# Experts' weights in 2.8 KB rows, their first piece split by VectorE, all row pieces issued by SyncE

## The chip, the cores and the metric

One NeuronCore of one Trainium2 chip. The metric is the device time of the kernel in microseconds, the median of several executions. The kernel before takes 1493.05 us.

## What is computed

One decoder layer on x of 4 x 512 tokens with 512 features, all in fp32: latent attention with 16 heads, a cross mixing with a context, and a feed-forward stage with 8 experts of width 352, of which each token takes 2, and a shared expert of width 704. What matters here is the last:

```python
gates = jax.nn.softmax(xf @ router_w.T, axis=-1)
topv, topi = lax.top_k(gates, 2)
masked = zeros.at[rows, topi].set(topv);  masked /= masked.sum(-1) + EPS
for each expert e:
    routed += (_silu(xf @ wg_e) * (xf @ wu_e)) @ wd_e * masked[:, e]
shared = _silu(xf @ sg) * (xf @ su) @ sd
return x + routed + shared
```

## The kernel before

The kernel is one block in which each engine has a program written out by hand, and all order between them is by semaphores. Every fp32 matmul is done as three fp32r matmuls (`mm3`, lines 307 to 309) on a high and a low part of both operands; so each operand is *split*: a copy rounded to fp32r is the high part, and a subtraction gives the low part.

The attention stage takes about the first 950 us, the mixing some 50 more, and the feed-forward stage the last 500. This last stage runs in *units*. A unit is one tile of 128 token rows through one half of the shared expert or one routed expert. There are 16 units of the shared expert's first half, then the tiles of the 8 experts (36 here, each expert has at least 3), then 16 units of the shared expert's second half, in which each token's two routed results are gathered and added (`picked`). `units` (from line 517) gives the order to all engines, which run it through the function `unit` that each of them has.

What the engines do in unit n:

- TensorE transposes `hid` of unit n-1 (L1624), multiplies `xT` with the gate and up weights (24 matmuls of 352 columns), and multiplies `hidT` of unit n-1 with the down weights (9 of 512 columns).
- ScalarE copies `hidT` high (`hid_part`), takes the silu, copies `xT` high for unit n+1 (`x_part`), and copies the result `y_out` out of PSUM and stores it (`take_routed`).
- DVE splits `hidT` (`hid_low`, L1065), turns the rows of unit n+1 in blocks of 32x32 (`x_turn`, L1343, which waits for the DMA of `rows`), multiplies `hid` (L1354) and splits `xT` (`x_low`, L1348).
- SP loads the rows of unit n+2 into `rows` as soon as `x_turn` has read those of n+1. There is one such buffer. A load of routed rows is four pieces of 32 partitions with 512 B runs (`load_group`, L554). SP issues two of the pieces and ScalarE, behind its `x_part`, the other two; near the end SP issues all four.

The weights of an expert are one buffer `ew_raw` (gate and up, 4 blocks of 704 columns, then down, 3 blocks of 512) and a doubled split buffer `ew`. GpSimd loads `ew_raw` (`load_expert`, L750 and L753) as soon as the last expert's pieces have been split. The split goes by four `PIECES`: 1408, 1408, 1024 and 512 columns. In the second unit of each expert (`split=e + 2`) ScalarE makes the high parts of the first three ahead of its silu, and the fourth at the end of the unit, behind `y_out`. DVE subtracts the first piece and GpSimd the other three (`expert_low`, L1243 and L782). The kernel's own layout of the gate and up weights in DRAM gives each partition one run of 11,264 B.

Of the kernel before, what the change touches and what calls it, by code (L numbers as in the profile page):

```python
# [64 lines left out]
def decoder_kernel(nc, x, proj_w, proj_b, heads_w, uq_b, uv_b, o_b, ctx_t, qk_w, qk_b,  # L65
                   router_w, gate_up_w, down_w, out):
    xv = x.rearrange("(t p) d -> p t d", p=P)
    ov = out.rearrange("(t p) d -> p t d", p=P)
    sorted_dram = nc.dram_tensor("sorted_rows", [((LAPS - 1) * FILL + 4) * P, D], F32, kind="Internal").ap()
    routed_dram = sorted_dram  # L70
# [4 lines left out]
    with ExitStack() as life:  # L75
# [442 lines left out]
        def units(eng, begin, unit, end, router):  # L518

            begin()
            for n in range(1, ROUTER_STEPS + 1):
                router.get(n, none)()
                unit(n, 0, 0, "shared", n, "shared", n - 1, split=1 if n == ROUTER_STEPS else None)
            with eng.Fori(ROUTER_STEPS + 1, TT) as n:
                unit(n, 0, 0, "shared", n, "shared", n - 1)
            eng.wait_ge(slots_ready, 1)  # L530

            def expert(e, before, final=False):
                start = first_unit(eng, e, others=1)
                unit(start, (e + 1) % 2, e % 2, "routed", None, before, TT - 1, opens=e + 1, ahead=True)
                stop = first_unit(eng, e + 1)
                unit(start + 1, (e + 1) % 2, (e + 1) % 2, "routed", None, "routed", None, split=e + 2, ahead=not final)
                with eng.Fori(start + 2, stop) as n:
                    unit(n, (e + 1) % 2, (e + 1) % 2, "routed", None, "routed", None, ahead=not final)

            expert(0, "shared")  # L540
            with eng.Fori(1, E - 1) as e:
                expert(e, "routed")
            expert(E - 1, "routed", final=True)
            start = first_unit(eng, E)
            unit(start, (NE - 1) % 2, NE % 2, "combined", 0, "routed", None, opens=NE - 1)
            with eng.Fori(1, TT - 1) as t:
                unit(start + t, (NE - 1) % 2, (NE - 1) % 2, "combined", t, "combined", t - 1)
            unit(start + (TT - 1), (NE - 1) % 2, (NE - 1) % 2, "combined", TT - 1, "combined", TT - 2, more=False)
            end(start + TT)
# [19 lines left out]
        def _(sp):  # L569
# [17 lines left out]
            sp.dma_start(ob_sum[0:1, :], o_b).then_inc(ob_loaded, 16)  # L587
            for n in range(4):
                sp.dma_start(sorted_dram[(FILL * (LAPS - 1) + n) * P:(FILL * (LAPS - 1) + n + 1) * P, :], zero_rows[:]).then_inc(zeroed, 16)
            sp.wait_ge(fold_split, 2)  # L590
# [67 lines left out]

            def load_sorted(n, groups):
                sp.wait_ge(x_turned, n)  # L660
                sp.sem_inc(rows_loading, 1)
                for a in groups:
                    load_group(sp, n, a)
# [10 lines left out]
            sp.wait_ge(scattered, 16 * 2 * TT)  # L674
            alone = first_unit(sp, E - 1, others=1) + 3
            stop = first_unit(sp, E)
            load_sorted(TT, range(G))
            load_sorted(TT + 1, range(G))
            with sp.Fori(TT + 2, alone) as n:
                load_sorted(n, range(G - 2))  # L680
            with sp.Fori(alone, stop) as n:
                load_sorted(n, range(G))
            load_dealt(stop, 0)
# [6 lines left out]
        def _(pool):  # L690
# [56 lines left out]
            def load_expert(pos):  # L747

                hold(pool, ew_split, 2 * pos)
                pool.dma_start(ew_raw[:, 0:KD * 2 * EH], gate_up_w[pos]).then_inc(ew_loaded, 16)  # L750
                for k in range(KH):
# [47 lines left out]
            pool.wait_ge(slots_ready, 1)  # L799
            pool.wait_ge(zeroed, 16 * (FILL * (LAPS - 1) + 4))  # L800
            pool.wait_ge(norm4_ready, TT)
# [29 lines left out]
        def _(act):  # L831
# [170 lines left out]

            def unit(n, slot, last_slot, stage, tile, last_stage, last_tile, opens=None, split=None, more=True, ahead=False):
                hid_part(n - 1)
                if split is not None:
                    act.wait_ge(y_ready, n - 1)
                    expert_high(split, PIECES[:3])
                silu(n)
                if more:
                    x_part(n + 1)  # L1010
                if ahead:
                    for a in range(G - 2, G):
                        load_group(act, n + 2, a)
                if last_stage == "routed":
# [12 lines left out]
        def _(dve):  # L1027
# [202 lines left out]
            def center4(b, s):  # L1230
# [7 lines left out]
                   center4, none)  # L1238

            def expert_low(pos):  # L1240
                dve.wait_ge(ew_high, 4 * pos + len(low_pieces(pos, "vector")))
# [142 lines left out]

            def unit(n, slot, last_slot, stage, tile, last_stage, last_tile, opens=None, split=None, more=True, ahead=False):
                hid_low(n - 1)
# [7 lines left out]
                if split is not None:  # L1394
                    expert_low(split)

# [8 lines left out]
        def _(pe):  # L1405
# [234 lines left out]

            def unit(n, slot, last_slot, stage, tile, last_stage, last_tile, opens=None, split=None, more=True, ahead=False):
                turn_hid(n - 1)
# [64 lines left out]
```

## Time and profile before

| | |
|---|---|
| median of 3 runs | 1493.05 us (1489.17 to 1494.84) |
| the profiled execution | 1498.65 us, its span 1497.0 us, granted clock 0.964 |
| TensorE matmul busy | 1362.1 us, 91% of the span |
| TensorE weight loads busy | 1122.4 us, 75% |
| DVE | 939.2 us, 63% |
| ScalarE | 664.3 us, 44% |
| GpSimd | 746.4 us, 50% |
| weights' loads | 10 of 1408 KB, 20 of 256 KB and 10 of 192 KB, issued by GpSimd |
| pieces of `rows` in the routed units | 80 issued by SP, 64 by ScalarE, 64 KB each |

The busy shares are of the whole span, and stages differ. What an engine waits for in one stage is read from the waits, the timeline and the windows of that stage. In the rows further down PE is TensorE's matmuls, PEld its weight loads, DVE is VectorE, ACT ScalarE, POOL GpSimd and SP SyncE; an engine's name with a q is its sequencer. The DMA queue q0 is that of GpSimd, q1 that of SP and q10 that of ScalarE.

### The profile page before, as it was taken

What the parts mean: (1) busy time and instruction counts of PE and PEld (TensorE: products, weight loads), DVE (VectorE), ACT (ScalarE), POOL (GpSimd) and SP (SyncE); (2) the same over time, 40 slices, a digit from 0 to 9 for tenths busy, and PEclk for the clock granted to TensorE, in tenths of its full rate; (3) what the DMA queues carried; (4) which work ended last, traced back from release to release, by engine and by line L of the source; (5) the groups of instructions that cost most, each with busy time, mean ns of one, the idle gap of its engine ahead of it and who ended that gap; (6) DMA issues with size and microseconds to landing.
All of it is one profiled execution on the core that took longest, in us unless ns stands there. A gap on an engine that the chain in (4) does not pass through costs nothing.

```text
span 1497.0 us, 23827 instructions
## 1 busy us (share of the span) xinstructions
PE 1362.1 (91%) x6406; PEld 1122.4 (75%) x6407; DVE 939.2 (63%) x1701; ACT 664.3 (44%) x1426; POOL 746.4 (50%) x792
## 2 busy tenths in 40 slices
PE   4978989999999998999999877988999999989996
PEld 3756768778677776877877566777998888879885
DVE  5636767777777776767777658657553334334664
ACT  2335655555554655546556334423223444434221
POOL 1116768777777777867777611030722223322332
PEclk9998999999999999999999989988999999999998
DMA  5237867777777777776774300351633434442453
GB/s 200 101 118 224 245 188 233 222 204 228 207 216 228 201 225 205 220 228 195 226 202 134 97 14 1 64 179 42 249 111 123 134 130 133 160 152 85 153 152 118
DMA packets 145186, 245.03 MB, mean 164 GB/s; under 512 B 35089, under 2 KB 61713, under 8 KB 143730
## 3 DMA queue, kind: packets, MB, share of 16 engines
q1 hardware_dynamic: 88034, 106.39, 23.9%
q0 software_dynamic: 30272, 106.59, 23.0%
q10 hardware_dynamic: 26832, 31.48, 7.0%
q8 instruction: 22, 0.36, 0.1%
q14 instruction: 26, 0.21, 0.0%
HBM read 128.88 MB, written 48.37 MB: 118 GB/s over the span
## 4 chain that ended last, share of the span: by engine, by line
PE 29%; DMA 8%; DVE 6%; ACT 4%; issue 4%; POOL 3%; ACTq 1%; DVEq 0%; POOLq 0%; SPq 0%
PE bank L307 9%; PE bank L308 8%; PE bank L309 8%; DMA rows<-sorted_rows 4%; DMA picked<-sorted_rows,choice_row 4%; POOL pT L721 1%; PE bank L1624 1%; DVE xn L1050 1%; ACT probs L944 1%; DVE stats L1037 1%; DVE xnT L1065 1%; POOL picked L823 1%; PE bank L1582 1%; ACT probs L833 1%; ACT ew L833 0%
## 5 line engine op out<-in xcount | busy, mean ns | idle before, releaser
L721 POOL TENSOR_TENSOR pT<-block_t,pT 128x512 fp32r<-128x512 f32 x256 | 328.2, 1292 | 122.6 <-ACT pT L833 121.8
L887 ACT ACTIVATE probs<-bank,negmax 128x512 f32<-128x512 f32 x256 | 175.9, 687 | 324.4 <-DVE negmax L1135 275.0
L1123 DVE STREAM_TRANSPOSE block_t<-regroup 128x512 f32<-128x512 f32 x256 | 178.9, 699 | 33.5 <-DMA regroup<-probs 33.5
L307 PE MATMUL bank<-ew,xT 128*128 128x352 f32 (+1 forms) x544 | 187.3, 344 | 3.2 <-DVE xT L1348 3.0
L308 PE MATMUL bank<-ew,xT 128*128 128x352 f32 (+1 forms) x544 | 180.5, 332 | 0.0
L309 PE MATMUL bank<-ew,xT 128*128 128x352 f32 (+1 forms) x544 | 180.3, 331 | 0.0
L1135 DVE TENSOR_REDUCE negmax<-bank 128x1 f32<-128x512 f32 x256 | 173.5, 678 | 10.0 <-PE bank L309 9.2
L782 POOL TENSOR_TENSOR ew<-ew_raw,ew 128x1408 f32 (+5 forms) x29 | 65.5, 2281 | 193.4 <-ACT ew L833 193.4
L833 ACT ACTIVATE pT<-block_t 128x512 fp32r<-128x512 f32 x256 | 158.6, 621 | 0.9 <-DVE block_t L1123 0.7
L498 POOL DMA_DIRECT2D regroup<-probs x256 | 127.1, 503 | 29.8 <-ACT probs L887 25.4
L307 PE MATMUL bank<-ckvT,qT 128*128 128x512 f32 x256 | 107.5, 420 | 35.2 <-ACT probs L887 23.3
L1154 DVE TENSOR_TENSOR resid<-resid,bank 128x512 f32<-128x512 f32 x128 | 85.6, 669 | 51.8 <-PE bank L309 51.7
L1068 DVE SCALAR_TENSOR_TENSOR qT<-bank,qb_now,qT 128x512 fp32r<-128x512 f32 x64 | 48.1, 751 | 106.9 <-ACT qT L905 106.9
L307 PE MATMUL bank<-pT,ckv 128*128 128x512 f32 x256 | 109.4, 427 | 2.7 <-POOL pT L721 2.7
L307 PEld LDWEIGHTS bank<-ew,xT 128*128 128x128 f32 x544 | 107.1, 197 | 6.2 <-issue 3.1
L743 POOL TENSOR_TENSOR mixT<-mix_f,mixT 128x512 fp32r<-128x512 f32 x64 | 82.6, 1290 | 58.1 <-ACT mixT L833 58.0
L307 PE MATMUL bank<-n_sb,mixT 128*128 (+1 forms) x256 | 105.4, 412 | 2.3 <-POOL mixT L743 2.3
L308 PEld LDWEIGHTS bank<-ew,xT 128*128 128x128 f32 x544 | 107.5, 198 | 0.0
L309 PEld LDWEIGHTS bank<-ew,xT 128*128 128x128 f32 x544 | 106.8, 196 | 0.0
L309 PE MATMUL bank<-n_sb,mixT 128*128 (+1 forms) x256 | 102.8, 401 | 0.0
L308 PE MATMUL bank<-n_sb,mixT 128*128 (+1 forms) x256 | 102.3, 400 | 0.0
L308 PE MATMUL bank<-pT,ckv 128*128 128x512 f32 x256 | 101.7, 397 | 0.0
(204 smaller groups left out, 3088.0 us busy)
## 6 DMA issues: line engine op xcount, KB each, us to landing
cqT<-cq_latents POOLq DMA_DIRECT2D x30, 1536.0 KB, 9.5
regroup<-probs SPq DMA_DIRECT2D x512, 64.0 KB, 3.1
regroup<-probs ACTq DMA_DIRECT2D x256, 64.0 KB, 3.2
regroup<-probs POOLq DMA_DIRECT2D x256, 64.0 KB, 2.7
inv_row<-inverse_sums SPq DMA_DIRECT2D x64, 256.0 KB, 3.8
sorted_rows<-zero_rows SPq DMA_DIRECT2D x60, 256.0 KB, 6.8
ew_raw<-gate_up_w POOLq DMA_DIRECT2D x10, 1408.0 KB, 6.5
sorted_rows<-y_out ACTq DMA_DIRECT2D x36, 256.0 KB, 2.1
```

The source lines that it names most:

```text
L307: pe.matmul(acc, lhs[1], rhs[0], start=first, stop=False)
L308: pe.matmul(acc, lhs[0], rhs[1], start=False, stop=False)
L309: return pe.matmul(acc, lhs[0], rhs[0], start=False, stop=final)
L498: eng.dma_start(regroup[32 * a:32 * a + 32, slot, g], probs[32 * g:32 * g + 32, slot, a]).then_inc(done[slot], 16)
L721: pool.tensor_tensor(pT[:, 1, j, :], block_t[:, j], f32(pT[:, 0, j, :]), ALU.subtract).then_inc(pt_low, 1)
L743: pool.tensor_tensor(mixT[:, x // 2 % 2, x % 2, 1, :], mix_f[:], f32(mixT[:, x // 2 % 2, x % 2, 0, :]), ALU.subtract).then_inc(mixT_low, 1)
L782: op = pool.tensor_tensor(ew[0:rws, pos % 2, 1, c0:c1], ew_raw[0:rws, c0:c1], f32(ew[0:rws, pos % 2, 0, c0:c1]), ALU.subtract)
L833: return act.activation(dst, src, ACT.Copy, scale=scale)
L887: act.activation(probs[:, (u + 1) % 2, :, s, :], bank[s % 2][:].rearrange("p (a k) -> p a k", a=G), ACT.Exp, bias=negmax[:, n % 8:n % 8 + ...
L1123: dve.transpose(block_t[:, j].rearrange("p (b r) -> p b r", r=32), regroup[:, w % 2].rearrange("p g t (j k) -> p (g t) j k", j=QT)[:, :, j ...
L1135: dve.tensor_reduce(negmax[:, n % 8:n % 8 + 1], bank[s % 2][:], AX.X, ALU.max, negate=True).then_inc(negmax_ready, 1)
L1154: dve.tensor_tensor(resid[:, t, :], resid[:, t, :], bank[6 + m % 2][:], ALU.add).then_inc(out_added, 1)
```

## The change

Three things are changed. The gate and up weights are laid out in DRAM as 4 planes of 128 rows of 2,816 B, and `load_expert` reads them with one DMA in that form; the buffer in SBUF is the same. The first piece of an expert's weights is split by DVE alone (`expert_first`): it copies the high part, waits until all four high parts are there, and subtracts; ScalarE copies only the second and third piece ahead of the silu, and the fourth where it was. For the expert loaded first nothing changes in this. And all four pieces of `rows` are issued by SP in all units. With that the rows past the end of the sorted tiles, which ScalarE read ahead, and the four stores that filled them with zeros are no longer there, and the last expert is an ordinary turn of the loop.

```diff
-    sorted_dram = nc.dram_tensor("sorted_rows", [((LAPS - 1) * FILL + 4) * P, D], F32, kind="Internal").ap()
+    sorted_dram = nc.dram_tensor("sorted_rows", [(LAPS - 1) * FILL * P, D], F32, kind="Internal").ap()
...
-            def expert(e, before, final=False):
+            def expert(e, before):
                 start = first_unit(eng, e, others=1)
-                unit(start, (e + 1) % 2, e % 2, "routed", None, before, TT - 1, opens=e + 1, ahead=True)
+                unit(start, (e + 1) % 2, e % 2, "routed", None, before, TT - 1, opens=e + 1)
                 stop = first_unit(eng, e + 1)
-                unit(start + 1, (e + 1) % 2, (e + 1) % 2, "routed", None, "routed", None, split=e + 2, ahead=not final)
+                unit(start + 1, (e + 1) % 2, (e + 1) % 2, "routed", None, "routed", None, split=e + 2)
...
-            for n in range(4):
-                sp.dma_start(sorted_dram[(FILL * (LAPS - 1) + n) * P:(FILL * (LAPS - 1) + n + 1) * P, :], zero_rows[:]).then_inc(zeroed, 16)
...
-            def load_sorted(n, groups):
+            def load_sorted(n):
                 sp.wait_ge(x_turned, n)
                 sp.sem_inc(rows_loading, 1)
-                for a in groups:
+                for a in range(G):
                     load_group(sp, n, a)
...
-                pool.dma_start(ew_raw[:, 0:KD * 2 * EH], gate_up_w[pos]).then_inc(ew_loaded, 16)
+                pool.dma_start(ew_raw[:, 0:KD * 2 * EH].rearrange("p (k c) -> p k c", k=KD), gate_up_w[pos].rearrange("k p c -> p k c")
+                               ).then_inc(ew_loaded, 16)
...
                 if split is not None:
                     act.wait_ge(y_ready, n - 1)
-                    expert_high(split, PIECES[:3])
+                    expert_high(split, PIECES[1:3])
                 silu(n)
                 if more:
                     x_part(n + 1)
-                if ahead:
-                    for a in range(G - 2, G):
-                        load_group(act, n + 2, a)
...
+            def expert_first(pos):
+
+                rws, c0, c1 = PIECES[0]
+                dve.wait_ge(ew_loaded, 64 * pos + 64)
+                dve.tensor_copy(ew[0:rws, pos % 2, 0, c0:c1], ew_raw[0:rws, c0:c1]).then_inc(ew_high, 1)
+                dve.wait_ge(ew_high, 4 * pos + 4)
+                expert_low(pos)
+
...
                 if split is not None:
-                    expert_low(split)
+                    dve.wait_ge(y_ready, n - 1)
+                    expert_first(split)
...
-        "gate_up_w": gu.reshape(NE, G, KD, 32, 2 * EH).transpose(0, 1, 3, 2, 4).reshape(NE, P, KD * 2 * EH),
+        "gate_up_w": gu.reshape(NE, G, KD, 32, 2 * EH).transpose(0, 2, 1, 3, 4).reshape(NE, KD, P, 2 * EH),
```

## Rows read from the trace of the kernel before

**Rows 1.** Windows: PE, PEld, DVE, ACT, POOL busy us (count), clock, DMA share, GB/s.

```profile
1090.68:1096.91 6.23, 6.23 (x37) 5.79 (x36) 3.12 (x6) 1.50 (x4) 4.12 (x6) 1.00 0.41 151
...
1140.55:1150.09 9.54, 6.39 (x38) 5.66 (x36) 1.75 (x4) 2.12 (x5) 0.00 (x0) 0.99 0.69 241
1150.09:1158.10 8.01, 7.90 (x37) 7.04 (x38) 3.12 (x6) 2.18 (x6) 0.00 (x0) 0.80 0.31 93
...
1180.23:1187.42 7.19, 6.39 (x38) 5.66 (x36) 1.75 (x4) 2.12 (x5) 0.00 (x0) 1.00 0.71 230
1187.42:1194.44 7.02, 6.55 (x36) 5.88 (x37) 3.12 (x6) 2.18 (x6) 0.00 (x0) 1.00 0.29 94
1194.44:1201.72 7.28, 6.41 (x38) 5.69 (x36) 1.91 (x5) 5.66 (x9) 0.00 (x0) 1.00 0.28 90
...
1140.55:1385.51 244.96, 225.95 (x1226) 205.28 (x1225) 93.55 (x177) 99.02 (x198) 61.98 (x47) 0.96 0.40 134
```

**Rows 2.** Waits from 1140 to 1386: us in total, times, longest us.

```profile
PE bank L1624 <- DVE hid L1354: 16.9, 10, 3.2
...
DVE bank L1343 <- DMA rows<-sorted_rows: 25.6, 7, 5.3
```

**Rows 3.** Timeline (start us, us, instruction): a weights' load and two `x_turn`.

```profile
1175.22 0.55 POOL L750 DMA_DIRECT2D ew_raw<-gate_up_w  x1 [0.67 <-POOL ew L782]
...
1176.90 0.71 DVE L1343 STREAM_TRANSPOSE bank<-rows 128x512 f32<-128x512 f32 x1
...
1186.15 0.73 DVE L1343 STREAM_TRANSPOSE bank<-rows 128x512 f32<-128x512 f32 x1 [2.94 <-DMA rows<-sorted_rows]
```

**Rows 4.** DMA queues (packets, MB, share) in 1178.2:1181, in 1182:1183.5, in 360:361.5.

```profile
q0 software_dynamic: 99, 1.12, 98.6%
...
q0 software_dynamic: 121, 0.39, 73.0%
q1 hardware_dynamic: 134, 0.06, 16.0%
q10 hardware_dynamic: 90, 0.05, 11.6%
...
q0 software_dynamic: 100, 0.41, 76.5%
q1 hardware_dynamic: 73, 0.09, 18.9%
```

**Rows 5.** Timeline of ScalarE and DVE: a calm unit's silu, then a splitting unit.

```profile
1144.89 0.46 ACT L981 ACTIVATE silu_g<-bank 128x352 f32<-128x352 f32 x1 [2.02 <-PE bank L309]
...
1197.09 2.64 ACT L833 ACTIVATE ew<-ew_raw 128x1408 f32 x2
...
1199.63 1.05 ACT L833 ACTIVATE ew<-ew_raw 128x1024 f32 x1
...
1200.58 0.45 ACT L981 ACTIVATE silu_g<-bank 128x352 f32<-128x352 f32 x1
...
1201.39 0.60 ACT L833 ACTIVATE y_out<-bank 128x512 f32<-128x512 f32 x1
...
1202.15 1.61 DVE L1243 TENSOR_TENSOR ew<-ew_raw,ew 128x1408 f32 x1
...
1202.68 0.63 ACT L833 ACTIVATE ew<-ew_raw 96x512 f32 x1 [0.69 <-ACT y_out L833]
```

**Rows 6.** Timeline of the first units: DVE's and TensorE's long waits.

```profile
1010.05 0.73 DVE L1343 STREAM_TRANSPOSE bank<-rows 128x512 f32<-128x512 f32 x1 [6.11 <-DMA rows<-ffn_rows]
...
1014.39 0.90 PE L1624 MATMUL bank<-ident,hid 128*128 128x128 f32 x3 [3.56 <-DVE hid L1354]
```

**Rows 7.** Timeline of DVE: two short fp32 copies within SBUF.

```profile
1031.54 0.17 DVE L1300 COPY grid<-grid 128x8 f32<-128x8 f32 x1
...
1032.66 0.19 DVE L1300 COPY grid<-grid 128x64 f32<-128x64 f32 x1
```

**Rows 8.** Timeline of SP: four pieces of one load in the last expert.

```profile
1350.35 1.82 SPq L554 DMA_DIRECT2D rows<-sorted_rows  x4
```

More of the change, by code:

```diff
@@ L530, in units @@
             eng.wait_ge(slots_ready, 1)
-            def expert(e, before, final=False):
+            def expert(e, before):
                 start = first_unit(eng, e, others=1)
-                unit(start, (e + 1) % 2, e % 2, "routed", None, before, TT - 1, opens=e + 1, ahead=True)
+                unit(start, (e + 1) % 2, e % 2, "routed", None, before, TT - 1, opens=e + 1)
                 stop = first_unit(eng, e + 1)
-                unit(start + 1, (e + 1) % 2, (e + 1) % 2, "routed", None, "routed", None, split=e + 2, ahead=not final)
+                unit(start + 1, (e + 1) % 2, (e + 1) % 2, "routed", None, "routed", None, split=e + 2)
                 with eng.Fori(start + 2, stop) as n:
-                    unit(n, (e + 1) % 2, (e + 1) % 2, "routed", None, "routed", None, ahead=not final)
+                    unit(n, (e + 1) % 2, (e + 1) % 2, "routed", None, "routed", None)
             expert(0, "shared")
-            with eng.Fori(1, E - 1) as e:
+            with eng.Fori(1, E) as e:
                 expert(e, "routed")
-            expert(E - 1, "routed", final=True)
             start = first_unit(eng, E)
@@ L674, in _ @@
             sp.wait_ge(scattered, 16 * 2 * TT)
-            alone = first_unit(sp, E - 1, others=1) + 3
             stop = first_unit(sp, E)
[L677 to L682, printed above, removed]
+            load_sorted(TT)
+            with sp.Fori(TT + 1, stop) as n:
+                load_sorted(n)
             load_dealt(stop, 0)
@@ L799, in _ @@
             pool.wait_ge(slots_ready, 1)
-            pool.wait_ge(zeroed, 16 * (FILL * (LAPS - 1) + 4))
+            pool.wait_ge(zeroed, 16 * FILL * (LAPS - 1))
             pool.wait_ge(norm4_ready, TT)
@@ L1001, in begin, with unit @@
                 x_part(1)
-            def unit(n, slot, last_slot, stage, tile, last_stage, last_tile, opens=None, split=None, more=True, ahead=False):
+            def unit(n, slot, last_slot, stage, tile, last_stage, last_tile, opens=None, split=None, more=True):
                 hid_part(n - 1)
@@ L1383, in begin, with unit @@
                 x_low(1)
-            def unit(n, slot, last_slot, stage, tile, last_stage, last_tile, opens=None, split=None, more=True, ahead=False):
+            def unit(n, slot, last_slot, stage, tile, last_stage, last_tile, opens=None, split=None, more=True):
                 hid_low(n - 1)
@@ L1639, in begin, with unit @@
                 gate_up(0, 0)
-            def unit(n, slot, last_slot, stage, tile, last_stage, last_tile, opens=None, split=None, more=True, ahead=False):
+            def unit(n, slot, last_slot, stage, tile, last_stage, last_tile, opens=None, split=None, more=True):
                 turn_hid(n - 1)
```

## The prediction

> **What bounds the kernel now.** I read the windows of one unit each first, then the waits of TensorE, then the timeline at one place. A unit of the feed-forward stage (one tile of 128 rows through one expert) takes 6.23 us when nothing disturbs it, and TensorE is busy for all 6.23 [rows 1]: in the calm part matmuls are the bound. The stretch from 1140.55 to 1385.51 holds 34 units, nearly all of the routed experts' 36: 244.96 us [rows 1], where 34 x 6.23 = 211.8 would do. So 33.1 us are lost, at seven places, one for each expert that is loaded while another is computed. The reader is to see three kinds of loss:
> - *Rows come late.* The unit at 1140.55 takes 9.54 and the one at 1180.23 takes 7.19 [rows 1]. DVE waits seven times, 25.6 us in all, for the DMA that brings `rows` [rows 2].
> - *ScalarE is busy.* The unit at 1194.44 (7.28) [rows 1] holds the copies of an expert's weights ahead of the silu [rows 5].
> - *A clock drop afterwards.* The unit at 1150.09 takes 8.01 at a granted clock of 0.80, though TensorE is busy 7.90 of it [rows 1]: a stretch at 1.2 instead of 2.4 GHz after an idle TensorE. The mean clock of the whole stretch is 0.96, so about 0.04 x 245 = 9.8 us are lost there.
>
> TensorE's waits for `hid` in that stretch are 16.9 us [rows 2]; with the clock's 9.8 most of the 33.1 are named. The rest are short gaps.
>
> **How a row load comes late.** At 1175.22 GpSimd issues the next expert's weights. At 1176.90 DVE turns a tile and so frees `rows` for the next load, and the next turn starts only at 1186.15, 9.25 us later instead of 6.23 [rows 3]. TensorE lost 0.96 us in that unit and 0.79 in the next [rows 1], so a turn may come about 1.3 us late for nothing; at the first place (DVE idle 5.3, unit 3.31 too long) it is 2.0. From 1178.2 to 1181 only the weights' queue moves: 99 packets, 1.12 MB, no packet of SP's or ACT's queue, although pieces of `rows` were issued on both. From 1182 to 1183.5, when the 4 KB packets of `down_w` run, all three queues move side by side: 121, 134 and 90 packets [rows 4]. So a queue of 11 KB rows kept the small packets out, and smaller packets didn't. The attention stage says the same of another load from GpSimd made of 4 KB packets: 100 of them beside 73 of SP's [rows 4].
>
> **Part 1, weights in 2.8 KB rows.** 128 packets of 11,264 B become 512 of 2,816 B. A big one took 0.986 x 2.8 us x 16 engines / 99 = 0.446 us on its engine, so a quarter is 0.112; a 512 B packet took 0.16 x 1.5 x 16 / 134 = 0.029 [rows 4]. One turn of each is 0.141 us. Four pieces of `rows` are 32 packets on each engine, all now in SP's queue, so 32 turns: 4.5 us if every one of them meets a weight packet. The whole load then: 0.25 to the issue, about 0.9 to the first packet, 0.8 behind packets already under way (estimates from the first packets' delay at 1178.2), 4.5 and 0.7 to land, 7.2 us after the turn ends and 7.9 after it starts, against 9.25 to 11.6 before. That is 1.6 us later than 6.23, within or just over the allowance of 1.3 to 2.0. Where the first piece gets out ahead of the weights (four of the seven places), it is 24 turns and 6.8 us: nothing is lost. I take 0.4 us as the mean of what remains at a place; the bounds are 0 (all in time) and the present 16.9 / 7 = 2.4 (nothing changes).
>
> The Trainium skill ("DMA: Bandwidth & Descriptors", section "Queues, rings and completion order") says that a DMA engine goes round its queues packet by packet. The trace contradicts it for the 11 KB rows (no turn in 2.8 us) and agrees for the 4 KB ones; by that rule alone today's stall would not be there and smaller rows would change nothing.
>
> The smaller packets carry the same bytes at the same price per byte (bound above: a packet no cheaper than the 4 KB one, 0.145 us, makes 1.1 us more per load). Issued at 1175.22 [rows 3] and read from 1197.09 on [rows 5], the load, some 9 us long, has 13 us to spare: nothing.
>
> **Part 2, all pieces from SP.** ScalarE's queue loses two issues per unit, SP's gains two. Today ACT issues its two only after silu and `x_part`, about 1 us after SP's. SP can issue four in 1.82 us [rows 8], so the last leaves at about the same time. The last expert already does it like this without a wait. Cost and gain nothing by themselves; but in one queue the 32 packets take 32 turns instead of 16, which part 1 has already counted (16 turns would be 2.3 us cheaper). What stands behind them on SP is only the next load. The four stores of zeros that go (1 MB, 10 to 20 us after the start) lie behind SP's first loads and ahead of none that TensorE waits for: 0.
>
> **Part 3, the split.** Ahead of the silu stand three copies, 2.64 us for two and 1.05, so the silu starts at 1200.58, 6.1 us into the unit, where a calm unit has it at 4.3 (1144.89 after 1140.55) [rows 5]. TensorE's unit was 1.05 too long and the next 0.35: 1.4 us. Without one copy of 1.32 it starts at about 4.9 and `hid` is ready before TensorE asks. What is late next is `x_low` (0.3 us).
>
> DVE gets a copy of 128x1408 and then waits for ScalarE's last piece, which comes after `y_out` (1201.39, piece at 1202.68 and 0.63 long [rows 5]). Behind that wait on DVE are the subtraction (1.61), `hid_low` and `x_turn` of the next unit; TensorE waits for the first, and the next row load for the second. The copy costs between 0.5 us (128x64 and 128x8 differ by 0.02 us, 0.36 ns an element) [rows 7] and 1.6 (as the subtraction [rows 5]). I take 1.5. The chain from the start of the unit's transposes: `x_low` ends at 6.7, copy to 8.2, ScalarE's piece to 8.4, subtraction to 10.1, `hid_low` to 10.8, where TensorE wants it at 10.55: 0.3 us. So a split costs 0.3 + 0.3 = 0.6 us instead of 1.4, bounds 0 and 1.5.
>
> The Trainium skill ("VectorE: DVE Perf Modes", section "The perf-mode tier table (the rule you actually need)") gives an fp32 `tensor_copy` within SBUF twice the rate; 1,408 elements would then be about 0.8 us (estimate) and the last 0.3 us would go, 2 us in all. No row here has this copy writing fp32r.
>
> **Part 4, the first unit.** At 1002.2 an expert's weights are issued just ahead of the second tile's rows. DVE gets them at 1010.05 after 6.11 us of idling, the gates' softmax and the table load follow, and TensorE waits 3.56 us until 1014.39 [rows 6]. The load becomes 8 turns of about 0.2 us (estimate: 2 KB beside 2.8 KB at the rates above) and lands some 3 us earlier; the silu is then held by the gate matmuls (end near 1010.8), so 2.4 us are gained (0 to 3). The split that comes in the fourth shared unit adds DVE's copy where DVE is already late: 0.5 lost.
>
> **The sum.** Lost before at the seven places 33.1. Lost after: 7 x 0.6 split, 7 x 0.4 rows, one drop of the clock (1.7, for 3.4 us at half speed): 8.7. Gain 24.4, plus 2.4, minus 0.5: 26.3 us. The profiled execution took 1498.65 us (span 1497.0 and 1.65 around it), so 1472.3; it lies 5.6 above the median of 1493.05, and for the median I take the same 26: 1467.
>
> **The rivals.**
> - *A, the small packets stay locked out.* What keeps them out is the bytes or the DMA as a whole, not the size of its packets. For it: nothing of SP's queue moved while `gate_up_w` ran. Against it: the 4 KB load of the attention stage [rows 4]. Then only the splits' 3 x 0.8, the clock drop behind one of them (1.9), some 0.4 at the other four places and an earlier end for pieces that SP now issues at once (about 0.5 x 7) remain: 2.4 + 1.9 + 1.6 + 3.5 = 9 us, 1484.
> - *B, slower: one queue and many turns.* All 32 packets stand in line behind one weight packet each. From 0.21 us a turn on (9.25 less 2.65, over 32) a load is as late as today; at 0.30 the turn comes 12.2 us after the last, TensorE idles 4.3 and loses 1.7 of clock at each place: 42 us against 33.1, less 5 for splits, 1497, and with DVE's wait now pushing `x_turn` 1.7 us back after every split, 1501. Against it: 0.141 a turn by the rows. For it: in the attention stage SP got 73 turns to 100.
> - *C, all goes.* No row late, DVE's copy at the cheap end, no clock drop: 33 + 2.4 gained, 1458.
> - *The change doesn't do what it says:* adjacent rows are merged into larger packets again; that is A.
>
> **How the numbers follow.** Forecast, with C as its far end (1458 to 1476): 0.67. Between it and A, where about half of the row stalls stay: 0.07. A (1481 to 1489): 0.17. B (1497 to 1505): 0.09. The range leaves out B and the edges of C and A: 1459 to 1486. Half a per cent, about what a measurement of this kernel can tell from no change, is 7.5 us, so faster is below 1485.6 and slower above 1500.5. Faster: 0.67 + 0.07 + 0.06 of A = 0.80. Same: 0.11 of A and 0.02 of B = 0.13. Slower: 0.07 of B.
>
> **What would show it.** Right: in the routed stretch DVE's wait for `rows` falls from 25.6 to under 5 us, SP's packets run beside the weights' in the first 3 us of a load, the units' clock is 1.00, the split's unit is under 6.9 us, the stretch takes about 220. Wrong: windows in which the weights' queue moves alone; DVE waiting for ScalarE's last piece with TensorE idle before its down matmuls by over 1 us; the shared stage unchanged.

## The result, and the profile after

The kernel after takes 1486.24 us (median of 21 runs, 1481.32 to 1491.05), the kernel before beside it 1494.84 us (21 runs). The ratio is 0.9943, with an interval from 0.9932 to 0.9955: 8.6 us faster, where 26 had been forecast. Its profiled execution has a span of 1489.3 us against 1497.0.

Windows of single units after, with the columns of [rows 1]: the first two places' pairs, a splitting unit, the fifth place, and the 34 units together.

```profile
1141.30:1148.43 7.13, 6.39 (x37) 5.66 (x36) 1.75 (x4) 2.11 (x5) 0.76 (x2) 1.00 0.94 339
1148.43:1155.46 7.03, 6.56 (x36) 5.88 (x37) 2.99 (x6) 2.29 (x6) 0.00 (x0) 1.00 0.26 82
1161.70:1168.48 6.78, 6.50 (x37) 5.77 (x36) 4.83 (x8) 2.72 (x6) 4.31 (x1) 1.00 0.20 67
1174.72:1182.22 7.50, 6.39 (x38) 5.66 (x36) 1.75 (x4) 2.12 (x5) 0.74 (x2) 1.00 0.94 331
1182.22:1190.92 8.70, 8.12 (x37) 7.43 (x37) 3.12 (x6) 2.18 (x6) 0.00 (x0) 0.80 0.29 91
...
1271.35:1280.91 9.56, 6.40 (x37) 5.66 (x36) 1.75 (x4) 2.11 (x6) 0.73 (x2) 1.00 0.73 264
...
1141.30:1376.33 235.03, 220.87 (x1225) 199.90 (x1224) 98.72 (x184) 91.30 (x191) 74.62 (x49) 0.99 0.42 141
```

The stretch takes 235.03 us against 244.96 [rows 1]: 9.9 us gained, of which the stage behind it gives 1.5 back (113.0 us against 111.5), and the stretch begins 0.8 us later than before. That begin moves by up to 12 us between the profiled runs of all kernels here, so the stretch is the steadier measure. What is left above 34 x 6.23 is 23.2 us: seven splits of 0.55 to 0.57 (such as the unit of 6.78), and 19.1 at the seven loads. The clock is at its lower level in two units only, as in the one of 8.70 us. Waits from 1140 to 1386, as [rows 2]:

```profile
DVE bank L1342 <- DMA rows<-sorted_rows: 23.4, 10, 4.5
...
DVE ew L1242 <- ACT ew L827: 11.2, 7, 1.8
...
PE bank L1624 <- DVE hid L1353: 9.4, 7, 3.2
```

VectorE waits for rows almost as long as before (25.6 us in 7 waits). The forecast wanted under 5. The timeline of the second load shows why: SP issues the third and the fourth piece of the rows 0.37 and 0.87 us behind the weights' load, and VectorE then waits 3.19 us, as it did 2.94 in [rows 3]. By the records of single packets the third piece is through 2.6 us after its issue and the fourth after 6.3, so the wait is for the fourth.

```profile
1171.46 0.71 DVE L1342 STREAM_TRANSPOSE bank<-rows 128x512 f32<-128x512 f32 x1
...
1173.08 0.79 POOL L743 DMA_DIRECT2D ew_raw<-gate_up_w  x1 [0.69 <-POOL ew L776]
...
1173.45 0.32 SPq L553 DMA_DIRECT2D rows<-sorted_rows  x1
...
1173.95 0.32 SPq L553 DMA_DIRECT2D rows<-sorted_rows  x1
...
1180.95 0.73 DVE L1342 STREAM_TRANSPOSE bank<-rows 128x512 f32<-128x512 f32 x1 [3.19 <-DMA rows<-sorted_rows]
```

DMA queues in 1175.5:1177 (packets, MB, share), as [rows 4]:

```profile
q0 software_dynamic: 96, 0.54, 94.3%
q1 hardware_dynamic: 6, 0.00, 0.5%
```

The weights' packets are 0.54 MB / 96 = 5.6 KB: two rows of 2,816 B come out as one packet. SP's queue nearly stands still beside them, as it did beside 11 KB packets.

The splitting unit, as [rows 5]:

```profile
1161.77 0.88 DVE L1235 CAST ew<-ew_raw 128x1408 f32 x1
...
1163.22 0.63 ACT L827 ACTIVATE ew<-ew_raw 96x512 f32 x1 [0.64 <-ACT y_out L827]
...
1164.08 1.63 DVE L1242 TENSOR_TENSOR ew<-ew_raw,ew 128x1408 f32 x1 [1.43 <-ACT ew L827]
...
1164.17 8.22 POOL L776 TENSOR_TENSOR ew<-ew_raw,ew 128x1408 f32 x3 [22.11 <-ACT ew L827]
```

VectorE's copy takes 0.88 us, then it waits 1.43 us for ScalarE's last piece. GpSimd waits for the same piece, so that both subtract at once, and GpSimd's three subtractions take 8.22 us. In the trace of before they took 6.77 to 6.85, and its next load followed 0.7 us behind them too. This is the line that matters most below.

First unit [rows 6]: VectorE's wait for its rows is 4.32 us instead of 6.11.

The fifth place, with the unit of 9.56 us, has something of its own. SP needs 2.78 us for its four issues there, where it needed 1.81 at the second load; the third issue alone takes 1.29 us instead of 0.32. It starts within 0.1 us of a 16 KB packet of a further queue, q8. SP's timeline, and that queue in 1269:1272.5:

```profile
1269.07 2.78 SPq L553 DMA_DIRECT2D rows<-sorted_rows  x4
...
q8 instruction: 1, 0.02, 1.7%
```

The third piece stands 0.37 us behind the load here too, but its first packet leaves after 4.8 us instead of 1.0, and the place costs 5.5 us where the other six cost 1.7 to 3.7. The profiled runs of e5, e9, e12 and e15 below have such a *long issue* at one place each (1.26 to 1.57 us), beside a packet of q8 as well; in those of before, e6 and e8 one falls where no load starts. That the packet causes it is not shown.

### The profile page after: what moved, and what is told of

The parts are those of the page before. It is cut to its first block, busy times and chain, and to the rows that moved or that the text cites. A ratio compares the mean times of both kernels' runs of the same rounds, so it can differ in the third digit from the quotient of the medians.

```text
span 1489.3 us, 23887 instructions
## 1 busy us (share of the span) xinstructions
PE 1358.3 (91%) x6406; PEld 1116.7 (75%) x6407; DVE 945.7 (64%) x1710; ACT 654.2 (44%) x1417; POOL 759.2 (51%) x792
## 3 DMA queue, kind: packets, MB, share of 16 engines
q0 software_dynamic: 31552, 106.59, 23.2%
## 4 chain that ended last, share of the span: by engine, by line
PE 23%; DMA 8%; DVE 6%; issue 5%; ACT 5%; POOL 4%; ACTq 1%; SPq 1%; DVEq 0%; POOLq 0%
PE bank L307 7%; PE bank L309 7%; PE bank L308 7%; DMA picked<-sorted_rows,choice_row 4%; DMA rows<-sorted_rows 3%; PE bank L1582 1%; POOL pT L714 1%; ACTq L498 1%; POOL picked L817 1%; ACT probs L938 1%; DVE stats L1028 1%; DVE xn L1041 1%; ACT y_out L827 1%; ACT pT L827 1%; DVE bank L1342 1%
## 5 line engine op out<-in xcount | busy, mean ns | idle before, releaser
L307 PE MATMUL bank<-ew,xT 128*128 128x352 f32 (+1 forms) x544 | 183.5, 337 | 2.9 <-DVE xT L1347 2.8
L309 PE MATMUL bank<-ew,xT 128*128 128x352 f32 (+1 forms) x544 | 177.5, 326 | 0.0
L308 PE MATMUL bank<-ew,xT 128*128 128x352 f32 (+1 forms) x544 | 177.3, 326 | 0.0
L776 POOL TENSOR_TENSOR ew<-ew_raw,ew 128x1408 f32 (+5 forms) x29 | 76.5, 2663 | 172.5 <-ACT ew L827 172.4
L307 PE MATMUL bank<-ckvT,qT 128*128 128x512 f32 x256 | 107.5, 420 | 35.7 <-ACT probs L881 23.8
L307 PE MATMUL bank<-pT,ckv 128*128 128x512 f32 x256 | 109.0, 426 | 3.1 <-POOL pT L714 3.1
L307 PEld LDWEIGHTS bank<-ew,xT 128*128 128x128 f32 x544 | 104.3, 192 | 4.9 <-DVE xT L1347 2.6
L308 PEld LDWEIGHTS bank<-ew,xT 128*128 128x128 f32 x544 | 104.5, 192 | 0.0
L309 PEld LDWEIGHTS bank<-ew,xT 128*128 128x128 f32 x544 | 104.1, 191 | 0.0
L308 PE MATMUL bank<-ckvT,qT 128*128 128x512 f32 x256 | 102.0, 398 | 0.0
```

Of the source, the lines that this page charges most:

```text
L307: pe.matmul(acc, lhs[1], rhs[0], start=first, stop=False)
L308: pe.matmul(acc, lhs[0], rhs[1], start=False, stop=False)
L309: return pe.matmul(acc, lhs[0], rhs[0], start=False, stop=final)
L776: op = pool.tensor_tensor(ew[0:rws, pos % 2, 1, c0:c1], ew_raw[0:rws, c0:c1], f32(ew[0:rws, pos % 2, 0, c0:c1]), ALU.subtract)
```

## The experiments

Eighteen kernels, each timed beside the kernel before; compare ratios rather than times. Where a difference of two medians and the difference of their ratios part by a microsecond or more, both are given. A *place* is one of the seven loads. The *position* of a piece is its issue less the issue of the load of `gate_up_w`, both read from the timeline; *first* and *last packet* are read from the records of single packets.

| run | edit | us | ratio [interval] | 34 units |
|---|---|---|---|---|
| e1 | rows of 2.8 KB alone | 1496.4 | 1.0009 [0.9993, 1.0025] | 241.82 |
| e2 | split alone | 1484.3 | 0.9922 [0.9898, 0.9945] | 234.87 |
| e3 | all pieces by SP alone | 1494.9 | 1.0006 [0.9982, 1.0030] | 245.86 |
| e13 | split and SP | 1501.4 | 1.0053 [1.0033, 1.0072] | 248.51 |
| e14 | rows and split | 1480.5 | 0.9912 [0.9896, 0.9927] | 227.29 |
| e4 | after, no loads | 1475.2 | 0.9857 [0.9827, 0.9886] | 217.25 |
| e5 | after, VectorE's own semaphore | 1504.8 | 1.0053 [1.0033, 1.0073] | 255.51 |
| e6 | after, weights issued by SP | 1477.6 | 0.9870 [0.9850, 0.9890] | 221.79 |
| e7 | after, load in three bursts | 1493.7 | 0.9988 [0.9970, 1.0006] | 241.42 |
| e8 | e5 and e6 | 1475.8 | 0.9865 [0.9851, 0.9879] | 221.83 |
| e9 | e5, load 0.8 us later | 1479.9 | 0.9906 [0.9878, 0.9934] | 231.70 |
| e10 | e5, load 1.7 us later | 1480.7 | 0.9922 [0.9891, 0.9952] | 225.57 |
| e11 | before, e9's delay | 1495.6 | 1.0011 [0.9993, 1.0029] | 243.92 |
| e12 | e9 with 11 KB rows | 1499.4 | 1.0026 [1.0008, 1.0043] | 249.09 |
| e15 | e10 with 11 KB rows | 1479.4 | 0.9895 [0.9870, 0.9920] | 231.30 |
| e16 | after with rows of 1,408 B | 1473.5 | 0.9877 [0.9849, 0.9906] | 228.99 |
| e17 | e14 with rows of 1,408 B | 1476.4 | 0.9852 [0.9827, 0.9878] | 227.92 |
| e18 | e13, load 0.1 us later | 1498.8 | 1.0015 [0.9997, 1.0033] | 245.29 |

**The parts one by one.** e1, e2 and e3 are the parts of the shown diff, each alone in the kernel before.

> The kernel before with the new layout of the gate and up weights alone. In the profile of the changed kernel the weights' packets are 5,632 B (two rows of 2,816 B joined), and for about 2 us after a load begins no packet of SP's queue moves, where it was 3.5 us before with 11,264 B packets. Theory 1, other queues are kept out while about 8 packets per engine of GpSimd's queue go: the packets here are 5,632 B, the still stretch is again about 2 us, DVE's wait for rows falls from 25.6 to about 16 us, and the time falls by 4 to 7 us. Theory 2, the still stretch depends on the way the pieces of rows are issued and not on the packets: it is 3.5 us again and the time is that of before within 2 us.

> The kernel before with the new split alone. My prediction counted 0.8 us at each of seven places, 5.6 us; in the changed kernel the unit behind a split was 0.56 us too long where it was 1.4, and the drops of the clock fell from six to two. Theory 1, the split's effect is its own: -4 to -8 us. Theory 2, units are paced by the late rows, so a shorter split only waits elsewhere: within 2 us of before.

> The kernel before with all pieces of rows issued by SP alone. Theory 1, SP's first three pieces leave ahead of the weights' load and only the fourth is caught, but it then waits as long as any: within 2 us of before, with new short waits of DVE in the units behind a late one because four issues take 1.8 us. Theory 2, the earlier issue is what took away the clock drops: -4 us or more.

The split alone gives the whole gain, 11 us where 4 to 8 had been expected; the rows, the forecast's large term, give nothing alone. In e1 VectorE still waits 24.0 us for them, so its theory 1 is refuted. e3 fits its theory 1.

**How much the loads cost.** e4 drops the loads of the experts from the third on (they compute with old weights); e6 lets SP issue them, behind the row pieces in its own queue.

```diff
-                load_expert(pos)
+                hold(pool, ew_split, 2 * pos)
+                pool.sem_inc(ew_more, 64)
```

> The changed kernel without the weights' loads of positions 2 to 9 (the buffer keeps the weights loaded earlier, so these experts compute with wrong weights; all splits, waits and matmuls stay). Theory 1, the collision of a weights' load with the load of rows is what is left at the seven places: DVE's wait for rows falls from 23.4 to under 3 us, the routed stretch from 235 to about 216, and the time is about 19 us below the changed kernel's, 28 below before. Theory 2, the row loads are late by themselves (four issues on one queue): the waits stay above 10 us and the gain is under 8 us.

```diff
+                with sp.Fori(begin + 2, behind + 2) as n:
+                    load_sorted(n)
+                load_expert(sp, e + 2)
```

> The changed kernel with the weights of positions 2 to 9 loaded by SP, behind the four pieces of rows of the unit in which the buffer comes free, so in SP's own queue and in its order (2.8 KB rows as before). Theory 1, a piece of rows is late because it is issued while a load is under way (about 3.8 us to its first packet instead of 1.0, with 11,264 B and 5,632 B packets alike); here the next pieces are issued 6.2 us later, when the load is nearly through: DVE's wait for rows falls from 23.4 to under 6 us, and the time to 1470 to 1475. Theory 2, it is the sharing of the engines that makes rows late, in whatever order: the waits stay over 15 us, and the time within 4 us of 1486.

Without loads the stretch is 217.25 us, so after's seven cost 17.8 us there. The time fell by less, 11 us (13 by the ratios) where 19 had been expected: in the profiled run the stretch begins 3.1 us later than after's and what follows takes 0.9 us longer. In e6 the rows' waits are 0.4 us in all, and its time lies 2.6 us above the range given. What is late next is the store of `y_out`, seven times, which now runs beside the load: ScalarE at one place of e6,

```profile
1153.86 0.60 ACT L847 ACTIVATE y_out<-bank 128x512 f32<-128x512 f32 x1 [2.90 <-DMA sorted_rows<-y_out]
```

**VectorE's wait, taken away.** e5 gives VectorE a semaphore of its own for its copy, so that it needn't wait for ScalarE's last piece.

```diff
-                dve.tensor_copy(...).then_inc(ew_high, 1)
-                dve.wait_ge(ew_high, 4 * pos + 4)
+                dve.tensor_copy(...).then_inc(first_high, 1)
+                dve.wait_ge(first_high, pos)
```

> The changed kernel, with a semaphore of its own between DVE's copy and its subtraction, so that DVE no longer waits for ScalarE's last piece (11.2 us in seven waits in the changed kernel) and the next unit's hid_low and x_turn no longer stand behind that wait. Theory 1, this wait is what is left of the split (0.56 us in the unit behind each): the excess of these units goes to under 0.1 us, -4 us against the changed kernel (1482). Theory 2, the subtraction itself is too long for the place, wherever it starts: no change within 1 us.

It was to be a little faster, and is 18.6 us slower than after (16 by the ratios), slower than before. The split costs nothing now (0.01 us above 6.23), but GpSimd subtracts alone, in 6.92 us, and the load comes 0.8 us earlier against the turn of the rows. One place of e5, and its two units:

```profile
1164.46 6.92 POOL L777 TENSOR_TENSOR ew<-ew_raw,ew 128x1408 f32 x3 [27.42 <-ACT ew L828]
...
1171.20 0.71 DVE L1344 STREAM_TRANSPOSE bank<-rows 128x512 f32<-128x512 f32 x1
...
1172.07 0.79 POOL L744 DMA_DIRECT2D ew_raw<-gate_up_w  x1 [0.69 <-POOL ew L777]
```

```profile
1174.46:1183.71 9.25, 6.39 (x37) 5.66 (x36) 1.75 (x4) 2.11 (x6) 0.00 (x0) 0.96 0.74 272
1183.71:1193.14 9.43, 9.21 (x36) 8.35 (x37) 3.22 (x6) 2.08 (x6) 0.00 (x0) 0.68 0.27 83
```

The positions of the four pieces are about +0.1, +0.6, +1.1 and +1.6 us at six places (the seventh has the long issue), against -0.65, -0.15, +0.35 and +0.85 after. Three are late instead of one, the next turn comes 11.0 to 11.6 us after the last (13.3 once) instead of 9.2 to 9.8 (11.6 once), and the clock falls at all seven places instead of two. e8 is e5 with SP's loads, where the load can't overtake a piece:

> Both of the last changes that touch different losses: DVE's own semaphore and the weights on SP's queue. If both theories 1 hold and the two are independent: 4 us below the kernel with the weights on SP alone, 1466 to 1471, routed stretch about 213 to 216 us (34 x 6.23 = 211.8). If the later start of GpSimd's subtraction or of the load matters, less than the sum.

It is level with e6 (0.9865 against 0.9870), where 4 us less had been expected. So with the order held the own semaphore costs nothing and brings nothing that can be measured; alone it gives the longest stretch of all. e7 cuts the load of `gate_up_w` in three, each waited for, so that a piece finds a hole.

```diff
+                for k in range(0, KD, 2):
+                    pool.dma_start(ew_raw[:, o:o + 4 * EH]..., gate_up_w[pos, k:k + 2]...).then_inc(ew_loaded, 16)
+                    pool.wait_ge(ew_loaded, 80 * pos + 16 * (k // 2 + 1))
```

> The changed kernel with GpSimd's load in three bursts: planes 0 and 1 of gate and up (704 KB), wait until landed, planes 2 and 3, wait, then the down weights. Theory 1, a piece issued during a load waits for what is queued in front at that moment, so a burst of 704 KB (1.8 us on the engines) lets it in after at most 2 us: first packet after 2 to 2.5 us instead of 3.1 to 4.3, DVE's wait for rows falls from 23.4 to 8 to 14 us, -5 to -9 us against the changed kernel. Theory 2, the delay to the first packet is the same for any load under way: 3.4 us or more again, the waits stay over 20 us and the time within 3 us.

The rows' waits fall to 6.9 us, but the whole load takes some 17 us and experts of four tiles wait for it, so that e7 is 7 us slower than after, where 5 to 9 us less had been expected:

```profile
1248.11 2.32 ACT L830 ACTIVATE ew<-ew_raw 128x1408 f32 x2 [6.95 <-DMA ew_raw<-down_w]
```

**Moving the load by itself.** Up to here I held that only the load's moment counts and the rows' length doesn't. e9 and e10 delay e5's load by writes of zeros on GpSimd (e10 writes all of `picked`), e11 does so in the kernel before, e12 is e9 with 11 KB rows.

```diff
+                hold(pool, ew_split, 2 * pos)
+                pool.sem_inc(paused, 1)
+                pool.memset(picked[:, 0], 0.0)
+                pool.memset(zero_rows[:], 0.0)
                 load_expert(pos)
```

> The kernel after with VectorE's own semaphore (as e5), and ahead of every weights' load in the loop two writes of zeros by GpSimd into scratch (128x1024 and 128x512, some 1.6 us by the 0.52 us of a 128x512 write in the traces). The rows are still asked for before the load by 1.4, 0.9 and 0.4 us and the last piece with it. Theory 'order at the load's start': the place's first unit loses its wait of 5 us, the next unit's pieces are then asked for some 4 us into the load and may be late by 1 to 2 us: stretch 220 to 230 us against 255.5 of e5, 1474 to 1484 us. Rival 'e5 was slow because VectorE's work meets GpSimd's or SP's work at that moment, not because of the load's start': 1503 to 1507. Rival 'the load takes from the rows what it takes wherever it stands': 1500 to 1506 too, with the wait moved to the place's second unit (5 us there).

> As e9 with writes of 128x2048 and 128x512, some 2.6 us. All four pieces are asked for at least 1 us before the load; the next unit's are asked for 3 us into it. Theory 'order at the load's start': as e9 or better, 1472 to 1482. Theory 'the load's first 7 us are the bad ones, whichever unit meets them': the second unit of each place waits 2 to 3.5 us, stretch 232 to 240, 1486 to 1493, so worse than e9.

> The kernel before with e9's two writes ahead of the load alone, nothing of the change in it. Theory 'the change worked only through the moment at which the load starts': five of seven loads start 0.9 us after the turn of the rows in the kernel before and the pieces 0.1 to 1.4 us after them; now the pieces go 1.4 to 0.2 us ahead. Stretch 226 to 234 against 244.96, 1476 to 1486 us, as fast as the change or faster. Rival 'the gain is the split's own time and the rest is noise of the loads': 1493 to 1497.

> As e9 with the weights' rows of the kernel before (11,264 B each). Theory 'the length of the packets is of no account': within 3 us of e9. The prediction's own theory (rows of 2.8 KB let small packets through) asks for e9 faster by 5 us or more, since one or two pieces still meet the load at each place.

The delay gives e5 back 25 us (22 by the ratios), so the moment does count. It was 0.8 us in e9, not 1.6: the writes take less than their sum, and 0.7 us ahead of the issue overlap with them. e10 (+1.7) has all four pieces ahead, the unit behind the load takes 6.23 us at all seven places, the clock never falls, and the second unit of the place takes 1.4 to 2.0 too long: ScalarE waits there 2.76 to 3.40 us for the store of `y_out`, as in e6. One place of e9 goes against the order of issues: at the fourth, SP's long issue falls on the second piece, which stands at -0.26 and yet gets its first packet out only after 5.3 us; the place costs 6.8 us. But e12 refutes that the length is of no account: at the same positions as e9 (third piece +0.2 to +0.4) it is 19.5 us slower (18 by the ratios). e11 gains nothing, where 8 to 18 us had been expected: four of seven places end at positions of +0.2 to +1.4, which are as bad as before's; the other three, at e2's positions, lose 1.3 to 1.8 us less than before's. The second place in e9, then in e12:

```profile
1165.47:1172.94 7.47, 6.39 (x37) 5.66 (x36) 1.75 (x4) 2.11 (x5) 0.85 (x2) 1.00 0.95 331
1172.94:1180.10 7.16, 6.56 (x37) 5.87 (x37) 3.13 (x6) 2.19 (x6) 0.00 (x0) 1.00 0.27 87
```

```profile
1170.36:1179.19 8.83, 6.39 (x38) 5.66 (x36) 1.75 (x4) 2.12 (x6) 0.56 (x2) 1.00 0.74 281
1179.19:1187.93 8.74, 8.17 (x36) 7.48 (x37) 3.17 (x6) 2.07 (x6) 0.00 (x0) 0.80 0.29 90
```

**What the length does.** GpSimd's issue takes 0.55 us for 11 KB rows [rows 3] and 0.79 for 2.8 KB rows (above), and the load's first packet leaves 1.24 or about 1.50 us after the start of the issue, at the earliest. A piece's first packet leaves 0.97 us after its own. So, as an estimate, a piece is ahead of the load up to a position of +0.27 with 11 KB rows and up to +0.53 with 2.8 KB rows, and between the two stands the third piece of after. I call this the boundary. It holds for issues of usual length only: with the long issue, the third piece at after's fifth place and the second at e9's fourth were late ahead of it. The queues in the 0.25 us from 1.24 us behind an issue, first in e13 (issue at 1171.38, window 1172.62:1172.87), then in after (1173.08, window 1174.3:1174.55):

```profile
q0 software_dynamic: 11, 0.12, 290.3%
q1 hardware_dynamic: 31, 0.01, 17.6%
```

```profile
q1 hardware_dynamic: 40, 0.02, 24.6%
```

The four runs that this rule asked for were these; e13 and e14 are pairs of the diff's parts, e15 is e10 with 11 KB rows, e16 halves after's rows again (its packets are 4,224 B, three rows each):

```diff
-... "p (k c) -> p k c", k=KD), gate_up_w[pos] ...
+... "p (k c) -> p k c", k=2 * KD), gate_up_w[pos] ...
```

> The kernel after with the weights' rows of before (11,264 B). The pieces stand at -0.65, -0.15, +0.35 and +0.85 us from the load's issue. Theory 'first packet decides' (load's first packet at 1.24 us, piece's at 0.97, so the boundary is +0.27): the third piece is late too and the fourth queues behind it, 7 places of some 1.6 us more than after: stretch 244 to 249 us against 235.03, 1494 to 1500 us. Rival 'the layout is of no account': 1484 to 1488. The prediction's own theory: 1490 to 1500 as well, but then with late pieces of over 1 us more each.

> The kernel after with the last two pieces on ScalarE as before. By e2 the pieces stand at -0.70, -0.20, +0.02 and +0.50 us. Theory 'first packet decides' (boundary +0.53 with 2.8 KB rows): the fourth stands on the boundary, so it is served at some places or all, stretch 226 to 233, 1477 to 1483 us, faster than e2 (1484.3) and than after. Rival 'the layout is of no account': as e2, 1483 to 1487, with one late piece at each of 7 places.

> e10 with rows of 11,264 B. All four pieces stand 0.07 to 1.6 us ahead of the load, inside either boundary. Theory 'first packet decides': nothing lost at the first unit; the next unit's pieces come 3.7 to 5.2 us into the load: within 4 us of e10 (1480.7), stretch 224 to 229. The prediction's own theory: slower than e10 by 5 us or more, since these pieces wait behind long packets.

> The kernel after with rows of 1,408 B (half a row of after each). If the issue grows again by 0.25 us or more, the load's first packet comes at 1.75 us or later and the boundary moves to +0.8 or behind: theory 'first packet decides' then has the fourth piece (+0.85) on it or ahead: stretch 226 to 236, 1477 to 1487 us. The prediction's own theory: a piece that is late comes through sooner, first packet after 2 us in place of 3.1 to 3.7. Rival: shorter packets move fewer bytes a second, the load ends later and the next unit's pieces fall into it: 1488 to 1496.

All four came out as the rule has it, with e13 1.4 us above and e16 3.5 us below the range given, and the stretch of e15 2.3 us above. In e13 the third piece (+0.27 to +0.38) is late at all seven places. In e14 ScalarE's fourth piece stands at +0.50, on the boundary, and gets its first packets out after 1.3 to 1.9 us and its last after 4.7 to 6.3; the clock never falls. e15 is level with e10 (0.9895 against 0.9922, and the intervals overlap): where all pieces are ahead, 11 KB rows cost nothing, although the next unit's pieces are asked for during the load. At its fifth place SP's long issue put two pieces behind the load (+0.33 and +0.83): that unit lost 3.56 us, where the other places of the same kernel lost 0.00 to 0.01 in it. In e16 the issue takes 0.93 us and the first packet comes at 1.63 to 1.75; at four places all pieces are ahead, partly because GpSimd's load itself came up to 1 us later. The last two runs:

> e14 (layout and split, the last two pieces on ScalarE) with rows of 1,408 B. In e16 the load's first packet came 1.63 to 1.75 us after its issue, so the boundary stands at +0.7, and e14's pieces at -0.7, -0.2, +0.02 and +0.50: all four ahead at every place. Theory 'first packet decides': no unit of 9 us is left, what remains is the second unit's 1.4 to 1.9 us: stretch 224 to 228, 1470 to 1477 us. Rival 'e16 was fast for another reason (its load is spread wider)': as e16, 229 and 1473, with late fourth pieces left.

> e13 (split and all pieces from SP, rows of 11,264 B) with one write of zeros of 128x256 by GpSimd ahead of each load, by 0.52 us for 128x512 some 0.3 us. The third piece then stands near 0 and not at +0.35, ahead of the boundary of +0.27; the fourth stays late. Theory 'the layout is worth 0.25 us of the load's start and nothing else': the time of after, 1483 to 1489 us, stretch 233 to 238 against 248.51 of e13. Rival 'the rows' length acts in another way': it stays at 1498 to 1503.

e17 has all pieces ahead at six places and with 0.9852 is level with e16 within the intervals; at the seventh the fourth piece, at +0.61, was late, though the boundary was expected at +0.7. These two, e6 and e8 are the fastest that load all weights, 0.7 to 0.9% below after. e18 was to give e13 the time of after and didn't, because its write of 0.31 us moved the load by 0.11 us only: the third piece came to +0.12 at one place and to +0.22 to +0.25 at six. At +0.12 it is in time and the turn comes after 10.1 us; at +0.22 and once at +0.23 its first packet leaves in time and its last after 5.1 and 4.4 us, and the turn comes after 10.3 and 9.6 us; at the other +0.23, at +0.24 and +0.25 it is late and the turn comes after 10.8 to 11.2. That fits a boundary near +0.25, but whether a later start is *all* that the short rows give is not settled. At least one small thing more is in it: e18's one late piece of 11 KB rows at its first place had its last packet 7.0 us after issue, after's fourth pieces had theirs after 6.0 to 6.7 (six places).

## Why the prediction was wrong

*The bound, and where the loss sits:* right. The seven places hold all of it, with and without the change.

*Part 1, the rows:* this is the step that failed. "One turn of each is 0.141 us", piece against weight packet, doesn't happen. A piece asked for well behind the boundary, first of its queue, waits 3.1 to 4.3 us for its first packet and 5.2 to 7.9 for its last, beside 11 KB rows and beside 2.8 KB rows alike (calm: 0.97 and 1.5). The places' remainder was put at 2.8 us and one clock drop at 1.7, together 4.5; it is 19.1, of which the long issue at the fifth place has some 3. These 14.6 us are most of the 17.7 by which the gain fell short. The windows of [rows 4] were read wrongly: what lets the queues move side by side from 1182 on isn't the 4 KB packets. The trace of before shows it at the first place, 3.9 to 5.4 us after the load's issue (1142:1143.5):

```profile
q0 software_dynamic: 42, 0.47, 88.7%
q1 hardware_dynamic: 24, 0.01, 3.0%
q10 hardware_dynamic: 10, 0.01, 1.1%
```

The load's 42 packets are 11 KB ones (0.47 MB), and small packets go beside them. What had passed was the late pieces' own wait: it ended 4.0 us into the load at this place, 6.5 us into it at the second, where the pieces were issued 2.6 us in, and 8.1 us into it in e10, where they were issued 4.7 us in. What makes this wait 3 to 4 us long isn't shown. Another reading was open in the same trace, and e5 and e9 show it to be the right one: look which piece left before the load.

The Trainium skill ("DMA: Bandwidth & Descriptors", section "Queues, rings and completion order") has a DMA engine go round its queues packet by packet, but its packet is a group of descriptors, typically some 9 to 17, which the engine drains whole before it switches. The prediction took each record of the trace for such a packet. After's 96 records beside 6 disagree only with turns record by record. A load of 128 rows of 11,264 B is 8 records an engine, so the section, read with its groups, doesn't exclude the stall of before, and the prediction's sentence that by that rule it would not be there is wrong. No trace here shows the groups.

*Part 2, SP:* zero alone, as forecast (e3, 1.0006). But with the split it isn't zero: the pieces are 0.5 us apart on one queue, and -0.70, -0.20, +0.02, +0.50 on two, so SP moves the third and the fourth piece 0.35 us back. With 11 KB rows that crosses the boundary and costs 17 us (e13 against e2; 20 by the ratios); with 2.8 KB rows only the fourth crosses, 5.7 us (after against e14; 4.6 by the ratios).

*Part 3, the split:* the size was right: 0.56 us at each place against 0.6 (copy 0.88, not 1.5 but near the prediction's other estimate of 0.8; VectorE's wait 1.43, not 0.2). What I called the cost of the change was its main benefit, and it isn't in the sum: VectorE's wait puts its subtraction beside GpSimd's, GpSimd needs 1.3 to 1.4 us more, the load comes at +1.65 us after a turn instead of -0.1 to +0.9 (six of seven places), and two or three pieces get out ahead of it. e5, which takes the wait away, shows that this is worth 16 to 19 us in the kernel after. What it is worth against before isn't measured: no run has the split without that wait and with ScalarE's two pieces.

*Part 4, the first unit:* its wait fell by 1.8 us, and from the first turn to the second unit's transposes it takes 20.0 us instead of 21.9, near the 2.4 forecast. The stage behind the stretch lost 1.5 us in the profiled run, forecast at nothing; between other runs it varies by more than that, and I give no cause.

*The rivals:* A's time (1484) is near the result, and its condition is what was found, that the load as a whole keeps pieces out; its working had no phase in it, so that the number came so near is luck. "The change doesn't do what it says" was half true, with 5.6 KB packets. B's one queue was a real cost, by another mechanism than turns.

The three parts are thus not additive: rows and SP do nothing alone, SP is harmful once the split has put the load where it is, and the rows repair most of that.

## What to carry to other kernels

Where a large transfer and small ones that someone waits for are issued by different engines in every round, read on the timeline how many tenths of a microsecond lie between their issues before costing anything else; ordering them (here: the weights issued behind the rows by the same engine, or the load held back until the rows are out) was worth as much here as the best shape of the packets (e6 and e8 against e16 and e17), and with all small ones ahead the long rows cost nothing (e15 against e10). Taking a wait away can move such a load forward and cost more than the wait. An edit that adds nothing alone may be the one that holds another up: undo parts in pairs too.

## What the runs showed of the hardware that I had not expected

- GpSimd's three subtractions take 6.8 to 6.95 us alone (before, e5) and 8.2 us when VectorE's 1.63 us subtraction starts with them (after, e2): 1.3 to 1.4 us more on GpSimd, nothing on VectorE (1.61 in [rows 5]).
- The issue of one load on GpSimd takes 0.55, 0.79 and 0.93 us for rows of 11,264, 2,816 and 1,408 B of the same 1.4 MB, and its first packet leaves 1.24, 1.48 and 1.63 us after it began, at the earliest (e13, after, e16).
- A second late piece in the same queue gets its first packet 5.3 to 5.7 us after its issue and its last after 7.3 to 8.0 (e12, e13; 5.8 and 8.4 at the one place of e12 with the long issue).
- In eight of the twenty profiled runs one issue of a row piece by SP took 1.26 to 1.57 us instead of 0.32, each time within 0.1 us of a 16 KB packet of queue q8 (before, after, e5, e6, e8, e9, e12, e15).
- VectorE copies 128x1408 from fp32 to fp32r within SBUF in 0.88 us, where its subtraction of the same size takes 1.63.
